# A decoder layer on one core: gate products and input additions move from VectorE to GpSimd, and VectorE weighs rows with the scalar form

## The chip, the core and the metric

One core of a Trainium2 chip runs the whole program. It has five engines that each take their instructions in order and wait for one another by semaphores: TensorE (PE in the rows; PEld is its weight load), VectorE (DVE), ScalarE (ACT), GpSimd (POOL) and SyncE (SP), which here only issues transfers. The metric is the device time of one execution, in microseconds; the median of several is compared.

## What is computed

A decoder layer over 4 sequences of 1024 tokens with 256 features, in float32. Only the first of its three blocks is touched by the change. Cut to that:

```python
proj = einsum('btd,ed->bte', x, W_in)            # gate and value, 256 features each
g = sigmoid(gate)
v = conv(val, conv_w, 5 taps along time) + conv_b
h = tanh(a_param) * h + (g * v)[t]               # a scan along time, per feature
res = x + y @ W_out.T                            # y: all h
n1 = (res - mean) * rsqrt(var + eps) * ln_w + ln_b
x1 = layernorm(x + n1)                           # what the next block starts from
```

The second block is cross attention of x1 with a GRU cell, three iterations over the sequences in two pairs; the third routes each token to one of eight scaled experts. Each ends in a normalisation.

## The kernel before

The first block goes through the sequences b = 0 to 3 one behind the other, each in two halves of features, c = 0 and 1, of 128 partitions by 1024 tokens. The order of every engine's instructions is written out by hand, and the four sequences overlap in it.

Feature-major part. TensorE projects (`project`, L1118). ScalarE copies the values out of PSUM, makes the first of five taps with the bias, and the sigmoid of the gate (`values`, L525). VectorE adds the other four taps, each one operation of 128x1024 with a scalar per partition (`tap_step`, L1626, at L1631). The result, `cvs`, is multiplied by the gate: for c = 0 on GpSimd (`gate_product`, L957, signal `gated_half`), for c = 1 on VectorE, inside `scan` (L1646, signal `gated`). `scan` then runs the recurrence (L1649) and writes the result over the gates.

Token-major part. TensorE multiplies by `w_out` (`output`, L1135), in halves of four tiles of 128 tokens. VectorE adds the input (`residual`, L1660), takes bn_stats (L1664) and aggregates (L1668). GpSimd meanwhile adds `ln_b` to the input rows in place (`add_bias`, L949). ScalarE turns variances into roots (`window`, L545, which waits for the aggregated statistics that it reads) and VectorE forms the offsets (`offsets`, L1674). ScalarE normalises (`first_rows`, L558). Then VectorE's `second` (L1697) does for each half j of a sequence: multiply by `ln_w` (L1702), add the input with the bias (L1705), bn_stats (L1708), and at the end aggregate (L1712). ScalarE normalises once more (`second_rows`, L564), TensorE transposes (`transposes`, L1151), and ScalarE copies the result out twice (`new_slots`, L622). For sequences 0 and 1 TensorE's `low_parts` (L1172) and ScalarE's `low_slots` (L633) make a second, low part from it.

Orders that matter. VectorE, from L1761 on: taps of (1, 0), residual(0), taps of (1, 1), second(0), scan(1, 0), scan(1, 1), taps of (2, 0), residual(1), and so on with b one higher; first_tops and first_weights, the first steps of the attention, stand around scan(3, 1). ScalarE (L662 to L713): values(3, 1), window(2), new_slots(0), row_roots(1), low_slots(0), second_rows(1), window(3), ..., first_rows(2), new_slots(1). TensorE (L1302 to L1306): transposes(0), the first half of output(2), low_parts(0), the second half of output(2), transposes(1). GpSimd (L979 to L988): gate_product(b), then add_bias. SyncE loads the rows of sequence 2 over those of sequence 0 once its additions are done (L422, `add_done`).

The first unit of the GRU cell on TensorE starts at about 150 us; from there on the program is a series of such units (L1435).

Of the kernel before, what the change touches and what calls it, by code (L numbers as in the profile page):

```python
# [5 lines left out]
ALU = mybir.AluOpType  # L6
# [9 lines left out]
P = 128  # L16
# [4 lines left out]
B = 4  # L21
# [6 lines left out]
def decoder_layer(nc, x, xT, ctxT, vecs, w_inT, w_outT, wq, wkT, wvT, wihT, whhT, gateT, expertT,  # L28
                  lnw, lnb, ident_in, order_in, out, x1_dram):
    TOK, D = x.shape  # L30
    M = ctxT.shape[1] // B
    T = TOK // B
    C = D // P
# [39 lines left out]
    with root:  # L73
# [5 lines left out]
        def sem(name):  # L79
            return root.enter_context(nc.semaphore(name))  # L80
# [60 lines left out]
        tap_act, conv = sem("tap_act"), sem("conv")  # L141
        gated, gated_half, scanned = sem("gated"), sem("gated_half"), sem("scanned")
        out_mm, res_done, xb_done = sem("out_mm"), sem("res_done"), sem("xb_done")
# [265 lines left out]
        def tiles(j):  # L409
            return slice(j * TJ, (j + 1) * TJ)  # L410

        with nc.Block() as block:
# [535 lines left out]
            def _(pool):  # L948
# [7 lines left out]

                def gate_product(b):  # L957

                    n = C * b
                    pool.wait_ge(gate_ev, J * n + J)  # L960
                    pool.wait_ge(conv, TAPS * (n + 1))
                    pool.tensor_tensor(cvs[b % 2][:, 0, :], cvs[b % 2][:, 0, :], gates[:, b % 2, 0, :],
                                       ALU.mult).then_inc(gated_half, 1)

# [13 lines left out]
                pool.memset(pad[:, D + 1:ROW].bitcast(I32), SKIP).then_inc(pad_set, 1)  # L978
                gate_product(0)  # L979
                pool.wait_ge(consts_in, 80)  # L980
                gate_product(1)
                scale_context()
                add_bias(0)
                gate_product(2)
                add_bias(1)
                gate_product(3)
                add_bias(2)
                add_bias(3)  # L988

# [635 lines left out]
            def _(dve):  # L1625
# [9 lines left out]
                def taps(b, c):  # L1635
                    for i in range(TAPS):
                        tap_step(b, c, i)

                def scan(b, c):
                    n = C * b + c  # L1640
                    if c == 0:
                        dve.wait_ge(gated_half, b + 1)
                    else:
                        dve.wait_ge(gate_ev, J * n + J)
                        dve.wait_ge(conv, TAPS * (n + 1))
                        dve.tensor_tensor(cvs[b % 2][:, c, :], cvs[b % 2][:, c, :], gates[:, b % 2, c, :],  # L1646
                                          ALU.mult).then_inc(gated, 1)
                        dve.wait_ge(gated, b + 1)
                    dve.tensor_tensor_scan(out=gates[:, b % 2, c, :], data0=acol[:, c:c + 1].broadcast_to([P, T]),  # L1649
                                           data1=cvs[b % 2][:, c, :], initial=0.0, op0=ALU.mult,  # L1650
                                           op1=ALU.add).then_inc(scanned, 1)
# [44 lines left out]

                def second(b, lo=0, hi=J):  # L1697
                    for j in range(lo, hi):
                        part = res[:, b % 2, tiles(j), :]
                        weight = lw[:].rearrange("p (a d) -> p a d", a=1).broadcast_to([P, TJ, D])  # L1700
                        dve.wait_ge(n1_done, NT * b + TJ * (j + 1))
                        dve.tensor_tensor(part, part, weight, ALU.mult).then_inc(mul_done, 1)  # L1702
                        dve.wait_ge(mul_done, J * b + j + 1)
                        dve.wait_ge(xb_done, H2 * b + H2 // J * (j + 1))
                        dve.tensor_tensor(part, part, xts[b][:, j], ALU.add).then_inc(add_done, TJ)  # L1705
                        dve.wait_ge(add_done, NT * b + TJ * (j + 1))
                        for t in range(j * TJ, (j + 1) * TJ):
                            dve.bn_stats(st6[:, t, :], res[:, b % 2, t, :]).then_inc(bn2, 1)  # L1708
                    if hi == J:
                        dve.wait_ge(bn2, NT * (b + 1))  # L1710
                        for t in range(NT):
                            dve.bn_aggr(mvs[:, 1, t, :], st6[:, t, :]).then_inc(agg2, 1)  # L1712

                def hidden_parts():
# [55 lines left out]
                for i in range(1, TAPS):  # L1770
                    tap_step(1, 1, i)
                second(0)
                scan(1, 0)
                scan(1, 1)
                taps(2, 0)
                residual(1)
                tap_step(2, 1, 0)
                offsets(1)
                for i in range(1, TAPS):
                    tap_step(2, 1, i)  # L1780
                second(1)
                scan(2, 0)
                scan(2, 1)
                taps(3, 0)
                offsets(2)
                residual(2)
                tap_step(3, 1, 0)
                offsets(3)
                for i in range(1, TAPS):
                    tap_step(3, 1, i)  # L1790
                second(2)
                scan(3, 0)
                offsets(4)
                first_tops()
                scan(3, 1)
# [4 lines left out]
                first_attention(0)  # L1800
                second(3, 0, 1)

# [307 lines left out]
                candidate(0, 0)  # L2110
                second(3, 1, 2)
                offsets(6)
# [230 lines left out]
```

## Time and profile before

| | |
|---|---|
| median of 3 runs | 564.3 us (564.14 to 565.32) |
| the profiled execution | 565.15 us, its span 563.4 us |
| busy: PE, PEld | 509.6 us (90%), 368.2 us (65%) |
| busy: DVE, ACT, POOL | 437.1 us (78%), 344.0 us (61%), 251.0 us (45%) |

Busy shares are means over the whole span. A timeline row reads: start in us from the start of the span, duration in us, engine, line of the code, operation, output <- inputs, their shapes, how many of them stand in the row, and in brackets the idle time of the engine ahead of it with what ended it. A duration runs from when the instruction was let go to its end, so it can hold time in which it could not proceed.

### The profile page before, as it was taken

To read this page: it belongs to the slowest core of one execution; us is meant where nothing else is said; L and a number is where in the kernel's file an instruction comes from. 1 tells how busy PE (TensorE), PEld (TensorE's weight loads), DVE (VectorE), ACT (ScalarE), POOL (GpSimd) and SP (SyncE) were. 2 spreads that over 40 slices of the span, in tenths; PEclk is the share of its full clock that TensorE was granted. 3 is DMA by queue.
4 is the path that set the end of the run, shared out by engine and by line. 5 is a ranking of instruction groups with operands and counts; after the bars stand their busy time and mean duration, and the time that the engine had idled before them with its cause. 6 is when DMAs were issued, how large, how long until landed. Compare 5 with 4: busy or idle time off the path is not lost.

```text
span 563.4 us, 7293 instructions
## 1 busy us (share of the span) xinstructions
PE 509.6 (90%) x2190; PEld 368.2 (65%) x2190; DVE 437.1 (78%) x793; ACT 344.0 (61%) x608; POOL 251.0 (45%) x217
## 2 busy tenths in 40 slices
PE   6999986979779988999999999999988999997990
PEld 2465552745657666588768867885876788875770
DVE  2999999997798687869868985995776667866880
ACT  3557539786697564667467666755666565565451
POOL 0223050501223258536845555482445077476674
PEclk9999999989799999999999999999998999989995
DMA  8960202120022050000000000002112064366541
GB/s 286 323 189 2 75 1 74 74 75 2 0 76 76 1 151 1 0 2 0 2 0 1 0 1 0 2 1 76 38 37 76 1 247 138 108 186 184 157 145 33
DMA packets 28101, 39.98 MB, mean 71 GB/s; under 512 B 7421, under 2 KB 19838, under 8 KB 27776
## 3 DMA queue, kind: packets, MB, share of 16 engines
q1 hardware_dynamic: 24656, 31.10, 18.0%
q0 software_dynamic: 3408, 8.43, 4.1%
q8 instruction: 18, 0.29, 0.2%
q14 instruction: 19, 0.16, 0.1%
HBM read 25.70 MB, written 16.83 MB: 75 GB/s over the span
## 4 chain that ended last, share of the span: by engine, by line
PE 53%; DVE 7%; issue 5%; POOL 3%; ACT 3%; POOLq 0%; DVEq 0%; ACTq 0%
PE psum L1451 38%; PE psum L1541 6%; PE psum L1248 3%; PE psum L1387 2%; PE psum L1333 1%; PE psum L1512 1%; POOL gru L998 1%; DVE gru L1871 1%; DVE slots_full L1873 1%; POOL slots_lo L1013 1%; PE psum L1411 1%; PE psum L1397 1%; PE psum L1345 1%; ACT out_tile L807 1%; DVE gru L1844 1%
## 5 line engine op out<-in xcount | busy, mean ns | idle before, releaser
L1451 PE MATMUL psum<-slots_hi,w_hh 128*128 128x512 f32 x560 | 181.1, 405 | 6.2 <-DVE gru L1844 6.2
L1451 PEld LDWEIGHTS psum<-slots_hi,w_hh 128*128 128x128 f32 x560 | 103.8, 190 | 33.4 <-DVE gru L1844 7.5
L998 POOL TENSOR_TENSOR gru<-slots_full,gru 128x512 f32<-128x512 f32 x43 | 65.9, 1532 | 116.9 <-ACT gru L751 116.9
L1451 PE MATMUL psum<-slots_lo,w_hh 128*128 128x512 f32 x280 | 112.1, 400 | 0.0
L1451 PE MATMUL psum<-at,v_ih_pair 128*128 128x512 f32 x288 | 92.5, 406 | 3.1 <-DVE at L1750 3.1
L751 ACT ACTIVATE gru<-gru,vec 128x512 f32<-128x512 f32 x48 | 34.7, 723 | 60.4 <-DVE gru L1851 60.3
L1451 PEld LDWEIGHTS psum<-at,v_ih_pair 128*128 128x128 f32 x288 | 54.6, 193 | 19.7 <-DVE at L1750 3.4
L1844 DVE SCALAR_TENSOR_TENSOR gru<-psum,vec,gru 128x512 f32<-128x512 f32 x48 | 35.9, 747 | 39.6 <-PE psum L1451 32.7
L1131 PE MATMUL psum<-early_hi,w_in 128*128 128x512 f32 x128 | 57.8, 611 | 5.4 <-DMA early_hi<-in_xT 5.3
L1451 PEld LDWEIGHTS psum<-slots_lo,w_hh 128*128 128x128 f32 x280 | 53.3, 190 | 12.8
L1131 PEld LDWEIGHTS psum<-early_hi,w_in 128*128 128x128 f32 x128 | 24.7, 196 | 36.2 <-issue 34.0
L1871 DVE TENSOR_TENSOR gru<-gru 128x512 f32<-128x512 f32 x47 | 42.5, 904 | 6.4 <-ACT gru L758 3.0
L1013 POOL TENSOR_TENSOR slots_lo<-slots_full,slots_hi 128x512 fp32r<-128x512 f32 x32 | 46.7, 1458 | 0.6 <-DVE slots_hi L1897 0.6
L745 ACT ACTIVATE gru<-psum,brz 128x512 f32<-128x512 f32 x48 | 32.8, 682 | 23.2 <-PE psum L1451 23.2
L1541 PE MATMUL psum<-slots_full,w_tile 128*128 x156 | 44.8, 412 | 1.5 <-DVE w_tile L2073 1.3
L1036 POOL DMA_INDIRECT out<-out_tile,out_index x39 | 38.0, 973 | 15.7 <-ACT out_tile L807 7.7
L1873 DVE TENSOR_TENSOR slots_full<-gru 128x512 f32<-128x512 f32 x47 | 43.3, 922 | 1.6
L1028 POOL DMA_INDIRECT sorted_rows<-row_block,dest x32 | 32.6, 1019 | 18.9 <-ACT row_block L774 10.0
L1851 DVE TENSOR_TENSOR gru<-psum,gru 128x512 f32<-128x512 f32 x48 | 33.2, 691 | 7.6 <-PE psum L1451 6.0
L1007 POOL TENSOR_TENSOR ss_block<-sq_block 128x512 f32<-128x512 f32 x16 | 22.3, 1394 | 37.6 <-ACT sq_block L766 33.9
L758 ACT ACTIVATE gru<-psum,brz 128x512 f32<-128x512 f32 x48 | 32.6, 679 | 1.3 <-PE psum L1451 1.1
L1541 PEld LDWEIGHTS psum<-slots_full,w_tile 128*128 128x128 f32 x156 | 27.3, 195 | 8.6 <-issue 4.0
(249 smaller groups left out, 886.4 us busy)
## 6 DMA issues: line engine op xcount, KB each, us to landing
gathered<-sorted_rows SPq DMA_DIRECT2D x39, 129.0 KB, 2.7
x_scratch<-slots_full SPq DMA_DIRECT2D x8, 512.0 KB, 3.0
x_block<-x_scratch SPq DMA_DIRECT2D x8, 512.0 KB, 4.2
early_hi<-in_xT SPq DMA_DIRECT2D x3, 1024.0 KB, 6.2
x_tm<-in_x SPq DMA_DIRECT2D x4, 512.0 KB, 6.8
slots_full<-expert_plus SPq DMA_DIRECT2D x1, 2048.0 KB, 9.9
sorted_rows<-gru SPq DMA_DIRECT2D x1, 1032.0 KB, 11.9
early_hi<-in_xT SPq DMA_DIRECT2D x2, 512.0 KB, 5.2
```

The source lines that it names most:

```text
L745: act.activation(X(u), psum[:, R_B + u % 2, :], ACT.Sigmoid, bias=brz[:, c, 0:1]).then_inc(r_act, 1)
L751: act.activation(X(u), X(u), ACT.Tanh, bias=col(c, V_BIH + 2)).then_inc(n_act, 1)
L998: pool.tensor_tensor(DF(u), full[:, c, seq(k, h), blk(j)], X(u), ALU.subtract).then_inc(d_pool, 1)
L1013: last = pool.tensor_tensor(slots[1][:, c, b, blk(j)], full[:, c, b, blk(j)], slots[0][:, c, b, blk(j)].bitcast(F32), ALU.subtract)
L1036: pool.indirect_dma_start(out[:], bass.IndirectOffsetOnAxis(oidx[:, g % 4, t:t + 1], 0), og[:, i % (4 * TG), :], None, bounds_check=TOK - ...
L1131: last = pe.matmul(psum[:, bank + j, :], wi[:, k, at_col:at_col + P], xF[b % 2][:, k, cols_of(j)], start=k == 0, stop=k == C - 1)
L1451: last = pe.matmul(psum[:, bank, :], w, d, start=start and i == 0, stop=stop and i == len(pairs) - 1, skip_group_check=begun or late)
L1541: last = pe.matmul(expert_out(i), wT[:, i % TG, c, :], ew[:, c, bass.ds(off, D)], start=c == 0, stop=c == C - 1)
L1844: dve.scalar_tensor_tensor(out=X(u), in0=psum[:, HN_B, :], scalar=col(c, V_BHH + 2), in1=X(u), op0=ALU.add, op1=ALU.mult).then_inc(t_dve, 1)
L1851: dve.tensor_tensor(X(u), psum[:, XN_B, :], X(u), ALU.add).then_inc(t2_dve, 1)
L1871: dve.tensor_tensor(Z(u), Z(u), DF(u), ALU.mult).then_inc(e_dve, 1)
L1873: dve.tensor_tensor(full[:, c, seq(k, h), blk(j)], X(u), Z(u), ALU.add).then_inc(s_dve, 1)
```

## The change

GpSimd makes all eight gate products; `scan` on VectorE no longer multiplies and waits for `gated`, which now counts them. For sequences 0 to 2, `second` is taken apart: VectorE multiplies by `ln_w` (`weigh`), GpSimd adds the input (`add_input`), VectorE takes the statistics (`second_statistics`). For sequences 0 and 1, GpSimd's addition also waits until both scans of the next sequence are done, and VectorE's statistics stand behind the taps of the sequence after that. Sequence 3 stays on VectorE (`last_second`). VectorE's multiplication by `ln_w`, and the addition of the input that it keeps, become `scalar_tensor_tensor` with the scalar 1.0. `offsets(4)` moves behind `first_tops`.

```diff
@@ gpsimd
-                def gate_product(b):
-                    n = C * b
+                def gate_product(b, c):
+                    n = C * b + c
                     pool.wait_ge(gate_ev, J * n + J)
                     pool.wait_ge(conv, TAPS * (n + 1))
-                    pool.tensor_tensor(cvs[b % 2][:, 0, :], cvs[b % 2][:, 0, :], gates[:, b % 2, 0, :],
-                                       ALU.mult).then_inc(gated_half, 1)
+                    pool.tensor_tensor(cvs[b % 2][:, c, :], cvs[b % 2][:, c, :], gates[:, b % 2, c, :],
+                                       ALU.mult).then_inc(gated, 1)
+
+                def add_input(b, j):
+                    part = res[:, b % 2, tiles(j), :]
+                    pool.wait_ge(mul_done, J * b + j + 1)
+                    pool.wait_ge(xb_done, H2 * b + H2 // J * (j + 1))
+                    if b < B - 2:
+                        pool.wait_ge(scanned, C * (b + 2))
+                    pool.tensor_tensor(part, part, xts[b][:, j], ALU.add).then_inc(add_done, TJ)
...
-                gate_product(0)
+                gate_product(0, 0)
+                gate_product(0, 1)
                 pool.wait_ge(consts_in, 80)
-                gate_product(1)
+                gate_product(1, 0)
                 scale_context()
-                add_bias(0)
-                gate_product(2)
-                add_bias(1)
-                gate_product(3)
-                add_bias(2)
-                add_bias(3)
+                for b in range(B - 1):
+                    add_bias(b)
+                    gate_product(b + 1, 1)
+                    for j in range(J):
+                        add_input(b, j)
+                    if b + 2 < B:
+                        gate_product(b + 2, 0)
+                add_bias(B - 1)
@@ vector
                 def scan(b, c):
                     n = C * b + c
-                    if c == 0:
-                        dve.wait_ge(gated_half, b + 1)
-                    else:
-                        dve.wait_ge(gate_ev, J * n + J)
-                        dve.wait_ge(conv, TAPS * (n + 1))
-                        dve.tensor_tensor(cvs[b % 2][:, c, :], cvs[b % 2][:, c, :], gates[:, b % 2, c, :],
-                                          ALU.mult).then_inc(gated, 1)
-                        dve.wait_ge(gated, b + 1)
+                    dve.wait_ge(gated, n + 1)
...
-                def second(b, lo=0, hi=J):
...
+                def weigh(b, j):
+                    part = res[:, b % 2, tiles(j), :]
+                    weight = lw[:].rearrange("p (a d) -> p a d", a=1).broadcast_to([P, TJ, D])
+                    dve.wait_ge(n1_done, NT * b + TJ * (j + 1))
+                    dve.scalar_tensor_tensor(out=part, in0=part, scalar=1.0, in1=weight, op0=ALU.mult,
+                                             op1=ALU.mult).then_inc(mul_done, 1)
+
+                def second_statistics(b, j):
+                    dve.wait_ge(add_done, NT * b + TJ * (j + 1))
+                    for t in range(j * TJ, (j + 1) * TJ):
+                        dve.bn_stats(st6[:, t, :], res[:, b % 2, t, :]).then_inc(bn2, 1)
+                    if j == J - 1:
+                        dve.wait_ge(bn2, NT * (b + 1))
+                        for t in range(NT):
+                            dve.bn_aggr(mvs[:, 1, t, :], st6[:, t, :]).then_inc(agg2, 1)
+
+                def last_second(j):
+                    b = B - 1
+                    part = res[:, b % 2, tiles(j), :]
+                    weigh(b, j)
+                    dve.wait_ge(mul_done, J * b + j + 1)
+                    dve.wait_ge(xb_done, H2 * b + H2 // J * (j + 1))
+                    dve.scalar_tensor_tensor(out=part, in0=part, scalar=1.0, in1=xts[b][:, j], op0=ALU.mult,
+                                             op1=ALU.add).then_inc(add_done, TJ)
+                    second_statistics(b, j)
@@ vector, the order
-                second(1)
+                weigh(1, 0)
+                weigh(1, 1)
                 scan(2, 0)
                 scan(2, 1)
                 taps(3, 0)
+                second_statistics(1, 0)
+                second_statistics(1, 1)
                 offsets(2)
                 residual(2)
                 tap_step(3, 1, 0)
                 offsets(3)
                 for i in range(1, TAPS):
                     tap_step(3, 1, i)
-                second(2)
+                weigh(2, 0)
+                weigh(2, 1)
                 scan(3, 0)
+                second_statistics(2, 0)
+                second_statistics(2, 1)
+                first_tops()
                 offsets(4)
-                first_tops()
                 scan(3, 1)
```

## Rows read from the trace of the kernel before

**Rows 1.** One stretch of 34 us: length, then busy us of each engine
```profile
72.00:106.00 34.00, 28.90 (x94) 17.72 (x94) 32.69 (x57) 23.85 (x46) 8.94 (x6) 0.95 0.18 62
```
**Rows 2.** The chain of waits: start, us, what
```profile
157.53 2.16 DVE res L1705
159.71 1.42 DVE st L1708 x4
161.15 0.65 DVE mvs L1712 x8
```
**Rows 3.** Timelines of VectorE and GpSimd in sequence 0
```profile
19.73 1.28 DVE L1631 SCALAR_TENSOR_TENSOR early_lo<-early_lo,vec 128x1024 f32<-128x1024 f32 x1
21.11 3.19 DVE L1631 SCALAR_TENSOR_TENSOR early_lo<-early_lo,vec 128x1024 f32<-128x1024 f32 x1
19.78 3.45 POOL L962 TENSOR_TENSOR early_lo<-early_lo,gates 128x1024 f32<-128x1024 f32 x1 [18.36 <-DVE early_lo L1631]
```
**Rows 4.** Timelines of GpSimd and VectorE; last, a group of instructions (busy, mean ns)
```profile
103.75 2.37 POOL L962 TENSOR_TENSOR slots_full<-slots_full,gates 128x1024 f32<-128x1024 f32 x1 [25.07 <-DVE slots_full L1631]
103.79 2.35 DVE L1687 TENSOR_TENSOR rrs<-rrs,rss 128x8 f32<-128x8 f32 x1
162.40 0.17 DVE L1683 SCALAR_TENSOR_TENSOR nms<-mvs,rss 128x8 f32<-128x8 f32 x1 [0.61 <-ACT rss L556]
L1664 DVE BATCH_NORM_STATS2 st<-res 128x6 f32<-128x256 f32 x32 | 12.0, 418 | 0.5
```
**Rows 5.** Timeline of VectorE: scans, an addition, a gate product, a multiplication
```profile
27.00 2.28 DVE L1649 TENSOR_TENSOR_SCAN gates<-acol,early_lo 128x1024 f32<-128x1024 f32 x1
30.44 2.29 DVE L1649 TENSOR_TENSOR_SCAN gates<-acol,early_lo 128x1024 f32<-128x1024 f32 x1
53.10 1.23 DVE L1705 TENSOR_TENSOR res<-res,x_tm 128x1024 f32<-128x1024 f32 x1
62.42 1.20 DVE L1646 TENSOR_TENSOR slots_full<-slots_full,gates 128x1024 f32<-128x1024 f32 x1
118.18 1.23 DVE L1702 TENSOR_TENSOR res<-res,ln_w 128x1024 f32<-128x1024 f32 x1
```
**Rows 6.** Timeline of VectorE in residual(2)
```profile
106.07 0.68 DVE L1660 TENSOR_TENSOR res<-psum,x_tm 128x512 f32<-128x512 f32 x1
108.89 0.69 DVE L1660 TENSOR_TENSOR res<-psum,x_tm 128x512 f32<-128x512 f32 x1
```
**Rows 7.** Timeline of ScalarE from window(2) to first_rows(2)
```profile
98.94 0.30 ACT L554 ACTIVATE rss<-mvs,epsc 128x8 f32<-128x8 f32 x1
102.74 0.66 ACT L631 ACTIVATE slots_hi<-psum 128x512 fp32r<-128x512 f32 x1
106.18 0.30 ACT L573 ACTIVATE rrs<-rrs,epsc 128x8 f32<-128x8 f32 x1 [2.79 <-DVE rrs L1687]
108.54 4.04 ACT L567 ACTIVATE res<-res,nms,rss 128x256 f32<-128x256 f32 x8
116.08 4.03 ACT L561 ACTIVATE res<-res,nms,rss 128x256 f32<-128x256 f32 x8
```
**Rows 8.** Timelines of TensorE and VectorE: a half output and what waits for it
```profile
141.04 3.72 PE L1146 MATMUL psum<-w_out,gates 128*128 128x256 f32 x16
143.07 0.69 DVE L1660 TENSOR_TENSOR res<-psum,early_hi 128x512 f32<-128x512 f32 x1 [2.31 <-PE psum L1146]
```
**Rows 9.** Two stretches as in rows 1; behind POOL's stands the granted clock
```profile
97.60:101.00 3.40, 3.31 (x17) 3.32 (x18) 3.19 (x4) 3.34 (x8) 0.00 (x0) 0.55 0.00 0
110.40:113.00 2.60, 2.49 (x18) 1.78 (x17) 2.31 (x12) 2.37 (x6) 1.81 (x2) 1.00 0.00 0
```
**Rows 10.** Timeline of VectorE behind second(2)
```profile
126.64 2.25 DVE L1649 TENSOR_TENSOR_SCAN gates<-acol,slots_full 128x1024 f32<-128x1024 f32 x1
130.57 1.23 DVE L1728 CUSTOM_DVE_ANT_0 sc<-psum,inv 128x1024 f32<-128x1024 f32 x1 [1.30 <-PE psum L1248]
133.18 2.29 DVE L1649 TENSOR_TENSOR_SCAN gates<-acol,slots_full 128x1024 f32<-128x1024 f32 x1
```

More of the change, by code:

```diff
@@ L141, in decoder_layer @@
         tap_act, conv = sem("tap_act"), sem("conv")
-        gated, gated_half, scanned = sem("gated"), sem("gated_half"), sem("scanned")
+        gated, scanned = sem("gated"), sem("scanned")
         out_mm, res_done, xb_done = sem("out_mm"), sem("res_done"), sem("xb_done")
@@ L1695, in lows @@
                                           slots[0][:, :, b, tok_cols].bitcast(F32), ALU.subtract).then_inc(x1_lo, 1)
-                def second(b, lo=0, hi=J):
[L1698 to L1709, printed above, removed]
+                def weigh(b, j):
[9 more added lines that the diff above has]
+                    if j == J - 1:
                         dve.wait_ge(bn2, NT * (b + 1))
@@ L1771, in _ @@
                     tap_step(1, 1, i)
-                second(0)
+                weigh(0, 0)
+                weigh(0, 1)
                 scan(1, 0)
@@ L1775, in _ @@
                 taps(2, 0)
+                second_statistics(0, 0)
+                second_statistics(0, 1)
                 residual(1)
@@ L1800, in _ @@
                 first_attention(0)
-                second(3, 0, 1)
+                last_second(0)
                 def tops(f):
@@ L2110, in _ @@
                 candidate(0, 0)
-                second(3, 1, 2)
+                last_second(1)
                 offsets(6)
```

## The prediction

> **What bounds the kernel now.** I read the page first, then the busy time of each engine by stretch, then the chain of waits, then the timelines of single engines. The page has TensorE busy for most of the span, but that averages over two different stages. In the stage that the change touches (about 14 to 150 us: projection, taps, scan, output and both normalisations of the four sequences) VectorE works nearly without a gap: from 72 to 106 us it is busy for 32.69 of 34 us, TensorE for 28.90 and GpSimd for 8.94 [rows 1]. The chain of waits comes out of VectorE's own additions, L1705, at 157.5 us, and its statistics [rows 2]. So a microsecond more or less on VectorE ahead of that moves everything behind it, unless ScalarE or TensorE is the later one; GpSimd's idle time alone is worth nothing.
>
> **What two engines cost each other.** The one place where a large GpSimd product lies beside taps is in sequence 0. A tap runs from 19.73 to 21.01 at its usual 1.28 us. GpSimd's product is let go at 19.78 and takes 3.45 us, to 23.23; the next tap begins at 21.11 and takes 3.19 us [rows 3]. Undisturbed a product takes 2.37 us, and there a VectorE multiplication of only 8 columns (another of that size takes 0.17 us) takes 2.35 us, until the product has ended [rows 4]. The two engines take turns, whole instruction by whole instruction, whether VectorE's is the form with a scalar (the tap) or the plain one. Let in at 21.01, the product needs 2.22 us; VectorE pays 3.19 - 1.28 = **1.91 us for each GpSimd operation of 1024 columns that falls between two of its own with two operands in SBUF**. Operations with one operand there run on beside it: the 32 bn_stats of the residuals, among GpSimd's additions of the bias, have a mean of 0.418 us [rows 4].
>
> **The change, part by part.**
> Removed from VectorE, for each of sequences 0 to 2: one gate product, 1.20 us, and two additions of the input at 1.23 us, 3.66 us in all [rows 5]. Sequence 3 loses only its gate product, as its additions stay.
> The weighing in the form with a scalar is the same work in the tap's form: 1.28 against the multiplication's 1.23 us [rows 3, 5]. For sequences 0 to 2 the dependent wait between multiplication and addition goes, which hides those 0.05 us, so I count nothing; without that cover it would be 0.1 us a sequence, which I count for sequence 3.
> Sequence 0's second gate product can't start before the taps end, as the first scan does (27.00 to 29.28). No row shows a scan beside GpSimd's arithmetic. The bounds are a scan that shares nothing (GpSimd ends at 27.1 + 2.37 = 29.5) and one that keeps GpSimd out like a tap (29.28 + 2.22 = 31.5). A scan has two operands in SBUF as the tap has, the nearest row, so I take the latter: the second scan starts at 31.5, not 30.44 [rows 5], **+1.1 us**; by the other bound it is -0.9.
> The Trainium skill, "SBUF — State Buffer", section Who interferes with whom, says that a VectorE instruction with two SBUF inputs contends with a GpSimd instruction that reads SBUF, and that the later of the two blocks wholly. By it a scan would block too, which no run here has shown; with it the sum is the forecast, and without it the first rival.
> Sequence 0's later half, up to residual(1): GpSimd's product of sequence 1 falls beside the two weighings, and its two additions, held back until scan(1, 1), beside the four taps of sequence 2. Three turns at 1.91 are 5.73 us, less 3.66: **+2.1 us**. GpSimd itself has room: its two additions, with VectorE's turns between them, end before the fourth tap does, so the statistics behind the taps need not wait, and the next product falls beside bn_stats.
> Sequence 1's half is the same, +2.1, with two corrections. The product of sequence 3, which now stalls the 8-column multiplication for 2.35 - 0.17 = 2.18 us [rows 4], comes to lie beside bn_stats: -2.2. And offsets(2), whose roots have long been there now, follows straight behind the statistics that ScalarE takes them from: a wait like the 0.61 us at 162.40 [rows 4]. Together **+0.5 us**, so residual(2) begins at 106.07 + 3.6 = 109.7 [rows 6].
> **The new wait.** The statistics of sequence 1 end behind the taps of sequence 3 instead of ahead of two scans. Window 2 on ScalarE waits for them, and behind it on ScalarE's queue stand the copies of new_slots(0); TensorE's low_parts(0) wait for those, and behind low_parts(0) stands the second half of output(2). VectorE's statistics end at about 108.6; from window 2's first root to the end of the last copy it takes 98.94 to 103.40 = 4.46 us [rows 7], so to 113.1; a half output reaches VectorE 143.07 - 141.04 = 2.03 us after it starts [rows 8]: 115.1, and some 115.5 with the last low part and a TensorE that has idled (its granted clock was 0.55 behind the idle that ended at 97.6) [rows 9]. VectorE's own first two quarters would be through at 109.7 + (108.89 - 106.07) = 112.5 [rows 6]. **+3.0 us**, so +6.6 at the end of residual(2). ScalarE from 113.1 does roots and low halves, 106.18 to 108.54 = 2.36 us, then second_rows(1) from 115.5, 7.0 us later than the 108.54 of before; first_rows(2), begun at 116.08, moves by as much [rows 7], and weigh(2, 0) with it.
> **Sequence 2.** From 118.18 VectorE takes 8.46 us for second(2) and 2.2 for scan(3, 0), together some 10.6 [rows 5, 10]. Afterwards: 2.0 behind GpSimd's product, two weighings at 1.2, a turn of 1.9, the scan 2.2, 2.2 until the second addition is there, statistics 1.4 and aggregation 0.6 [rows 2]: 12.7 us. Of these 2.1 us more, 1.3 are the wait ahead of first_tops that there is now, and 0.45 are the three small operations of offsets(4), which move behind it: first_tops is 7.3 us later. The product ahead of scan(3, 1) is gone (-1.2), offsets(4) stands there (+0.5): scan(3, 1), at 133.18 now, is **6.6 us later** [rows 10]. What follows waits for that scan in both kernels and moves as it is; with sequence 3's 0.1 it is +6.7 us.
> The sum: 1.1 + 2.1 + 0.5 + 3.0 = 6.7; in sequence 2 ScalarE's path adds 0.4, first_tops 0.3, and the lost product with offsets(4) takes 0.7 back, so the rounded terms end at **+6.7 us**. The profiled execution took 565.15 us (span 563.4), 0.85 above the median of 564.3; it would become 571.85. Against the median: **571.0 us**.
> No DMA decides: the load of sequence 2's rows waits for the additions of sequence 0, which are done with taps(2, 0), a whole sequence ahead of residual(2); load_tm(3) and the saves behind it on SyncE's queue wait for later things anyway.
>
> **Rivals.**
> *Scans leave GpSimd alone.* For it: no row has the two together. Against it: the scan's operands. Sequence 0 then gives -0.9 for +1.1, and scan(3, 0) takes no turn, but first_tops then waits for the scores: 2.0 us less, 569.0 us.
> *The clock after the idle.* If TensorE, idle ahead of low_parts(0), falls to the lower of its two levels for output(2)'s half, transposes(1) and the value products, each loses what a piece of 16 transposes did: 3.3 us busy at a granted clock of 0.55, against 2.5 us at 1.00 [rows 9], so 3 x 0.8, and 573.4 us. For it: a new idle of the same kind; against it: the pieces behind it are short.
> *The form with a scalar runs beside GpSimd* (the other side). Place: the taps beside add_input, the weighings beside gate_product; it decides as soon as a GpSimd operation costs a tap less than 3.66 / 3 = 1.22 us. At no cost, sequence 0 gives 1.1 - 3.7 and sequence 1 -3.7 - 2.2 + 0.6, together -7.9 at residual(2); the new wait takes 2.6 back, and the product lost ahead of scan(3, 1) comes on top of ScalarE's -4.5: 559 us. Against it stands the tap of 3.19 us, which ends one tap's length behind the product.
> *It is absorbed:* the turns are paid, but ScalarE or TensorE was the later one at each hand-over: 564 to 565 us. Against it: VectorE idles for 1.3 of the 34 us of rows 1, so there is little to absorb it in.
>
> **How the numbers follow.** Forecast 0.50, scans free 0.20, the clock 0.15, the scalar form beside GpSimd 0.10, absorbed 0.05 (0.01 of it on the slow side of the bound). The range takes in the first three, with 1 to 2 us for hand-overs that I have rounded: 567.0 to 574.5. A difference of 0.2% (1.1 us) is about what a measurement of this kernel can tell from no change: faster 0.10, same 0.04, slower 0.86.
>
> **What would show it.** In the profile after: two taps of 3.2 us in each of taps(2, 0) and taps(3, 0); one weighing of each pair at over 3 us; the multiplication of 8 columns ahead of residual(2) back at 0.17; a VectorE wait of 2 to 3 us in residual(2) for L1146, and an idle of ScalarE of several us ahead of window 2; scan(0, 1) at 31.5. If the taps beside GpSimd take 1.3 us the forecast falls altogether; if scan(0, 1) starts at 29.6, the first rival holds.

## The result and the profile after

The changed kernel takes **572.92 us** (median of 9 runs, 571.48 to 574.52) against 564.23 us for the kernel before (10 runs, 561.89 to 565.32): a ratio of 1.0162, with a 95% interval of 1.0141 to 1.0182. It is slower, by some 9 us. The medians lie 8.7 us apart, where the forecast has 6.7. The profiled execution took 572.52 us (span 570.7), 7.37 us more than the 565.15 of the one before. The forecast was 571.0, with a range from 567.0 to 574.5.

Where the time came from is seen on VectorE first. It lost 12.2 us of work (four gate products at 1.20 us, six additions at 1.23) and is as busy as it was: 437.0 us, against 437.1. This is the page's line of the engines (busy us, share of the span, instructions).

```profile
PE 511.5 (90%) x2190; PEld 368.6 (65%) x2190; DVE 437.0 (77%) x783; ACT 343.5 (60%) x608; POOL 284.1 (50%) x227
```

And these are its groups of instructions for taps and weighings (behind the count: busy us, mean ns of one, idle time ahead).

```profile
L1642 DVE SCALAR_TENSOR_TENSOR early_lo<-early_lo,vec 128x1024 f32<-128x1024 f32 x16 | 25.2, 1578 | 2.5 <-ACT early_lo L536 1.4
L1642 DVE SCALAR_TENSOR_TENSOR slots_full<-early_lo,vec,slots_full 128x1024 f32<-128x1024 f32 x16 | 24.9, 1557 | 1.1
L1705 DVE SCALAR_TENSOR_TENSOR res<-res,ln_w 128x1024 f32<-128x1024 f32 x8 | 15.8, 2001 | 1.0 <-ACT res L561 1.0
```

The 32 taps took 44.2 us before and take 50.1 now; the eight weighings took 9.7 and take 15.8. That is 12.0 us more on operations that did not change in size. The stretch of [rows 1] shows the same from the other side: GpSimd went from 8.94 to 16.03 us, and VectorE stays nearly as full.

```profile
72.00:106.00 34.00, 27.02 (x78) 16.73 (x79) 31.36 (x50) 19.43 (x36) 16.03 (x9) 0.85 0.11 34
```

Now single operations: the timelines of VectorE and GpSimd in sequence 0 and at the taps of sequence 2, which answer to [rows 3, 5].

```profile
26.59 2.28 DVE L1653 TENSOR_TENSOR_SCAN gates<-acol,early_lo 128x1024 f32<-128x1024 f32 x1
31.05 2.29 DVE L1653 TENSOR_TENSOR_SCAN gates<-acol,early_lo 128x1024 f32<-128x1024 f32 x1 [2.18 <-POOL early_lo L961]
52.37 4.51 DVE L1705 SCALAR_TENSOR_TENSOR res<-res,ln_w 128x1024 f32<-128x1024 f32 x2
70.36 2.70 DVE L1711 BATCH_NORM_STATS2 st<-res 128x6 f32<-128x256 f32 x8
73.65 0.66 DVE L1664 TENSOR_TENSOR res<-psum,slots_full 128x512 f32<-128x512 f32 x1
...
26.81 4.21 POOL L961 TENSOR_TENSOR early_lo<-early_lo,gates 128x1024 f32<-128x1024 f32 x1 [5.39 <-DVE early_lo L1642]
52.60 3.21 POOL L961 TENSOR_TENSOR slots_full<-slots_full,gates 128x1024 f32<-128x1024 f32 x1 [4.14 <-DVE slots_full L1642]
61.44 6.53 POOL L971 TENSOR_TENSOR res<-res,x_tm 128x1024 f32<-128x1024 f32 x2 [5.63 <-DVE gates L1653]
```

GpSimd's product is let go 0.22 us after the scan has begun and takes 4.21 us where an undisturbed one takes 2.37 [rows 4]: the scan keeps it out until 28.87. Two weighings take 4.51 us in place of 2.4. The four taps of sequence 2, 5.42 us before, take 9.24 (61.20 to 70.44, a row of four): two turns of 1.91.

Then VectorE in residual(2), and ScalarE and TensorE ahead of its second half, which answer to [rows 6, 7, 8].

```profile
109.44 0.17 DVE L1687 SCALAR_TENSOR_TENSOR nms<-mvs,rss 128x8 f32<-128x8 f32 x1 [0.61 <-ACT rss L556]
109.72 0.17 DVE L1691 TENSOR_TENSOR rrs<-rrs,rss 128x8 f32<-128x8 f32 x1
109.83 0.69 DVE L1664 TENSOR_TENSOR res<-psum,x_tm 128x512 f32<-128x512 f32 x1
116.93 0.69 DVE L1664 TENSOR_TENSOR res<-psum,x_tm 128x512 f32<-128x512 f32 x1 [4.24 <-PE psum L1157]
120.73 1.25 DVE L1642 SCALAR_TENSOR_TENSOR slots_full<-early_lo,vec,slots_full 128x1024 f32<-128x1024 f32 x1
...
108.87 0.30 ACT L554 ACTIVATE rss<-mvs,epsc 128x8 f32<-128x8 f32 x1 [6.58 <-DVE mvs L1715]
112.66 0.66 ACT L631 ACTIVATE slots_hi<-psum 128x512 fp32r<-128x512 f32 x1
115.55 4.04 ACT L567 ACTIVATE res<-res,nms,rss 128x256 f32<-128x256 f32 x8
...
66.73 3.62 PE L1157 MATMUL psum<-w_out,gates 128*128 128x256 f32 x16
74.36 5.41 PE L1157 MATMUL psum<-w_out,gates 128*128 128x256 f32 x16 [4.02 <-DVE res L1664]
110.44 0.50 PE L1187 MATMUL psum<-slots_hi,neg 128*128 128x512 f32 x1 [1.66 <-ACT slots_hi L631]
113.37 0.79 PE L1187 MATMUL psum<-slots_hi,neg 128*128 128x512 f32 x1 [0.37 <-ACT slots_hi L631]
113.96 4.65 PE L1157 MATMUL psum<-w_out,gates 128*128 128x256 f32 x16
```

The chain is to be read from ScalarE: it has nothing to do for 6.58 us, until VectorE's statistics are there, and only then makes the copies. TensorE's low parts wait for the copies, and the half output behind them starts at 113.96. VectorE, done with its first two quarters at 112.7, waits 4.24 us. The last rows show something else: the same half output takes 3.62 us in one place, and 4.65 and 5.41 us behind stretches in which TensorE had little or nothing to do. Here are those stretches; the granted clock of TensorE, as a share of full speed, stands behind POOL's busy time.

```profile
74.40:79.70 5.30, 5.30 (x17) 4.38 (x18) 3.48 (x8) 0.00 (x0) 3.78 (x3) 0.68 0.02 3
109.00:114.00 5.00, 2.23 (x5) 1.09 (x6) 3.14 (x9) 4.94 (x13) 2.55 (x2) 0.86 0.28 105
114.00:119.00 5.00, 5.00 (x23) 4.24 (x21) 1.79 (x4) 5.00 (x12) 1.27 (x1) 0.79 0.28 105
```

At the end of the stage, VectorE's scan(3, 1) against the 133.18 of [rows 10]:

```profile
140.82 2.29 DVE L1653 TENSOR_TENSOR_SCAN gates<-acol,slots_full 128x1024 f32<-128x1024 f32 x1
```

It is 7.64 us later, and so is the first unit of the GRU cell on TensorE (157.81, from 150.17). From that unit to the end both executions take about the same, 412.9 and 413.2 us of span. That last figure varies from profile to profile by some 3 us (410.1 to 413.2 in the runs below, with the same instructions in it), so in the experiments the early stage is compared by scan(3, 1), and the time by the medians. scan(3, 1) has a scatter of its own: ahead of it first_tops waits for TensorE's scores (the matmuls of L1248 in the kernel before), which took 3.65 us in some profiles, these two among them, and 5.2 to 5.4 in others.

### The profile page after: what moved, and what is told of

It is laid out like the page before. It is cut to its first block, busy times and chain, and to the rows that moved or that the text cites. A ratio compares the mean times of both kernels' runs of the same rounds, so it can differ in the third digit from the quotient of the medians.

```text
span 570.7 us, 7297 instructions
## 1 busy us (share of the span) xinstructions
PE 511.5 (90%) x2190; PEld 368.6 (65%) x2190; DVE 437.0 (77%) x783; ACT 343.5 (60%) x608; POOL 284.1 (50%) x227
## 4 chain that ended last, share of the span: by engine, by line
PE 46%; DVE 10%; issue 7%; POOL 3%; ACT 2%; DMA 1%; POOLq 0%; SPq 0%; DVEq 0%; ACTq 0%
PE psum L1462 32%; PE psum L1552 6%; PE psum L1259 3%; PE psum L1344 1%; PE psum L1523 1%; DVE gru L1893 1%; PE psum L1398 1%; DVE slots_full L1895 1%; POOL gru L1009 1%; DVE gru L1866 1%; POOL sorted_rows L1039 1%; DVE gru L1873 1%; DVE slots_lo L1698 1%; POOL slots_lo L1024 1%; PE psum L1356 1%
## 5 line engine op out<-in xcount | busy, mean ns | idle before, releaser
L745 ACT ACTIVATE gru<-psum,brz 128x512 f32<-128x512 f32 x48 | 32.7, 681 | 23.3 <-PE psum L1462 23.3
L1047 POOL DMA_INDIRECT out<-out_tile,out_index x39 | 38.1, 977 | 15.8 <-issue 7.6
L1157 PE MATMUL psum<-w_out,gates 128*128 128x256 f32 x128 | 32.5, 413 | 4.7 <-DVE res L1664 4.0
L1157 PEld LDWEIGHTS psum<-w_out,gates 128*128 128x128 f32 x128 | 26.6, 211 | 10.5 <-DVE res L1664 4.4
```

What stands on the lines that cost most here:

```text
L1047: pool.indirect_dma_start(out[:], bass.IndirectOffsetOnAxis(oidx[:, g % 4, t:t + 1], 0), og[:, i % (4 * TG), :], None, bounds_check=TOK - ...
L1157: last = pe.matmul(psum[:, OB + q % 2, (t % 2) * D:(t % 2 + 1) * D], gates[:, b % 2, k, t * P:(t + 1) * P], wo[:, k, :], start=k == 0, sto ...
```

## The experiments

**Only the sizes of the operations, or their form?** First the form with a scalar was taken out of the changed kernel, then it was put alone into the kernel before.

```diff
-                    dve.scalar_tensor_tensor(out=part, in0=part, scalar=1.0, in1=weight, op0=ALU.mult,
-                                             op1=ALU.mult).then_inc(mul_done, 1)
+                    dve.tensor_tensor(part, part, weight, ALU.mult).then_inc(mul_done, 1)
```

(and the same for the additions of sequence 3)

> The changed kernel with its ten weighings and additions that stay on VectorE put back into the plain two-operand form. Theory (VectorE and GpSimd take turns by whole instructions whenever both read two operands, or GpSimd reads, in SBUF; the form does not matter): the second weighing of each pair still takes 3.1 to 3.2 us, its undisturbed length goes from 1.28 to 1.22, and the time stays within 0.2% of the changed kernel's 572.9 us. Rival (the form decides): if the scalar form lets GpSimd through sooner or costs more, the weighings beside gate_product change by over 0.5 us each and the time moves by 1.5 us or more, in either direction.

Measured: 573.31 us, ratio 1.0147 (1.0115 to 1.0180). The pair of weighings takes 4.53 us, with 4.51 in the changed kernel:

```profile
52.62 4.53 DVE L1705 TENSOR_TENSOR res<-res,ln_w 128x1024 f32<-128x1024 f32 x2
```

> The kernel before, with nothing changed but the form of the weighing and of the addition of the input: both in the form with a scalar. Theory (the form by itself is worth nothing): 1.28 us in place of 1.23 us for each of 14 operations of 1024 columns, of which the dependent wait hides a part; 564.3 to 564.9 us, within 0.2% of the kernel before. Rival (the form is slower or faster by itself): a time more than 0.2% away, with the operations at under 1.1 or over 1.35 us.

Its edit is the one above the other way round, in `second` of the kernel before (16 operations, not 14). Measured: 565.29 us against 564.1, ratio 1.0011 (0.9982 to 1.0041). A weighing takes 1.22 us and an addition 1.23. So the form by itself is worth nothing that these runs can tell, and it does not let VectorE past GpSimd either.

**Is it GpSimd's reading?** In the changed kernel the additions of the input on GpSimd were replaced by operations that only write: one iota of 384 columns for each, and in a second kernel two of 1024 columns, so that VectorE has as many neighbours. Both kernels leave out the additions of the input for sequences 0 to 2.

```diff
-                    pool.tensor_tensor(part, part, xts[b][:, j], ALU.add).then_inc(add_done, TJ)
+                    flat = part.rearrange("p t d -> p (t d)")
+                    pool.iota(flat, [[1, TJ * D]], base=0, channel_multiplier=1,
+                              allow_small_or_imprecise_dtypes=True).then_inc(filled, 1)
+                    pool.wait_ge(filled, J * b + j + 1)
+                    pool.iota(flat, [[1, TJ * D]], base=0, channel_multiplier=1,
+                              allow_small_or_imprecise_dtypes=True).then_inc(add_done, TJ)
```

> The changed kernel with GpSimd's six additions of the input left out; in the place of each stands an iota of 384 columns into the same rows, some 2 us by the 0.74 us of 128 columns, that writes SBUF and reads nothing. Waits and signals are the same. Theory (turns come from GpSimd's reading through what VectorE reads its second operand through): the taps of (2, 0) and (3, 0) go back to 5.4 us from 9.24 though GpSimd is as busy beside them, the scan of (3, 0) is not held up, and residual(1) begins 3.8 us earlier. Time some 564 to 567 us. Rival (whatever GpSimd does in SBUF holds VectorE, reading or writing): the taps stay at 8 to 9 us and the time at 571 to 573.

> As the kernel with one short iota in the place of each addition (whose iotas took 0.44 us only), but with two of 1024 columns each, about 2.2 us together, so that GpSimd is busy beside the taps for as long as with the addition, writing SBUF and reading none of it. The six additions of the input are left out. Theory (turns come from GpSimd's reading): taps(2, 0) and taps(3, 0) still take 5.4 us, the scan of (3, 0) 2.3 us. Rival (whatever GpSimd does in SBUF holds VectorE): taps of 2 us and more where an iota runs, taps(2, 0) at 8 to 9 us.

Measured, one execution of each: 561.08 and 561.52 us, less than the 564 to 567 that I had expected of the first: there residual(1) takes 6.5 us in place of 8.2 too, and the waits for TensorE in residual(2) are 1.22 and 1.42 us in place of 4.24. Timelines of VectorE and GpSimd with the long iotas:

```profile
60.91 5.43 DVE L1647 SCALAR_TENSOR_TENSOR early_lo<-early_lo,vec 128x1024 f32<-128x1024 f32 x4
120.09 2.28 DVE L1658 TENSOR_TENSOR_SCAN gates<-acol,slots_full 128x1024 f32<-128x1024 f32 x1
...
61.15 0.99 POOL L972 IOTA res<- 128x1024 f32 x1 [5.63 <-DVE gates L1658]
64.33 0.98 POOL L975 IOTA res<- 128x1024 f32 x1
120.52 0.98 POOL L975 IOTA res<- 128x1024 f32 x1 [0.50 <-POOL res L972]
```

Four iotas run between 61.15 and 65.31, under the four taps, and these take the 5.43 us of taps that have no neighbour; in the changed kernel they took 9.24. The scan at 120.09 takes 2.28 beside two more. So neither a busy GpSimd nor its writing holds VectorE; what is left of the addition is its reading of SBUF. This is what the Trainium skill, "SBUF — State Buffer", section Who interferes with whom, states of a GpSimd instruction that only writes, and the rows agree.

**The two moves one at a time.** All gate products on GpSimd with `second` as before, and the additions on GpSimd with the second gate products as before (both edits, against the changed kernel, are the change without its other half; GpSimd's order is shown, first for the gate products alone).

```diff
                 for b in range(B - 1):
                     add_bias(b)
                     gate_product(b + 1, 1)
-                    for j in range(J):
-                        add_input(b, j)
```

And for the additions alone:

```diff
-                gate_product(0, 1)
...
-                    gate_product(b + 1, 1)
                     for j in range(J):
                         add_input(b, j)
```

> One part alone: GpSimd makes all eight gate products, while the second normalisation stays wholly on VectorE in the old place and the plain form. Theory: sequence 0 pays 1.0 us at its second scan; in sequences 1, 2 and 3 a product beside the multiplication and addition of the sequence before costs a turn of 1.9 us and saves 1.2: +1.0 + 3 x 0.7 = +3.1 us, 567.3 us. Rival (the gate products are a gain, the additions the whole loss): -1.2 us for each of sequences 1 to 3, 561 to 564 us.

> The other part alone: GpSimd adds the input for sequences 0 to 2, with the statistics in their new places, while the second gate product of each sequence stays on VectorE ahead of its scan. Theory: per sequence two turns at 1.9 less two additions at 1.23 = +1.4 us; at sequence 1 less 2.2 (the 8-column multiplication goes free) plus 0.6 (wait for the roots); then the new wait in residual(2) of 3 to 4 us: +5 to +6 us in all, 570 us. Rival (the additions are cheap, the gate products are the loss): within 1 us of the kernel before.

Measured: gate products alone 565.78 us, ratio 1.0021 (1.0002 to 1.0039); additions alone 568.1 us, ratio 1.0054 (1.0025 to 1.0082). Rows of VectorE and TensorE in the first kernel, then of VectorE in the second:

```profile
53.68 3.21 DVE L1698 TENSOR_TENSOR res<-res,x_tm 128x1024 f32<-128x1024 f32 x1
137.42 2.28 DVE L1642 TENSOR_TENSOR_SCAN gates<-acol,slots_full 128x1024 f32<-128x1024 f32 x1
...
73.23 5.32 PE L1146 MATMUL psum<-w_out,gates 128*128 128x256 f32 x16 [2.22 <-DVE res L1653]
```

```profile
58.80 9.25 DVE L1640 SCALAR_TENSOR_TENSOR early_lo<-early_lo,vec 128x1024 f32<-128x1024 f32 x4
113.80 0.69 DVE L1669 TENSOR_TENSOR res<-psum,x_tm 128x512 f32<-128x512 f32 x1 [4.41 <-PE psum L1155]
139.56 2.29 DVE L1658 TENSOR_TENSOR_SCAN gates<-acol,slots_full 128x1024 f32<-128x1024 f32 x1
```

Each part slows the kernel by itself. Turns are in both: the addition that meets a gate product takes 3.21 us and not 1.23, and the four taps that meet two additions 9.25 and not 5.42. But most of either loss lies elsewhere. With the gate products alone scan(3, 1) comes 4.2 us later (137.42 against 133.18). Of these, 1.3 us are there when residual(1) starts (72.50 against 71.20); 1.6 and 1.7 more arise inside residual(1) and residual(2), where TensorE's second half takes 5.32 and 5.38 us at a granted clock of 0.68, in place of 3.72 and 3.69 at 1.00, and VectorE waits for it. With the additions alone scan(3, 1) comes 6.4 us later, residual(1) takes 1.7 us more and residual(2) 4.7. The new wait, here 4.41 us, belongs to the additions, whose statistics stand behind the taps.

By the ratios the first part costs 1.2 us (0.21%) and the second 3.0, where I had expected 3.1 and 5 to 6. Why the medians show less is not settled. The first profile's own execution took 567.8 us, 2.0 above its median, at a mean granted clock of 0.963; seven of the ten had 0.969 and took 565.0 to 566.6, so the low clock in the residuals need not have been in all of them. The program behind the first GRU unit took 2.2 us less in that profile than in the one of before (411.0 against 413.2).

**The new wait.** The copies were put ahead of the window that waits for VectorE's statistics.

```diff
                 values(3, 1)
+                new_slots(0)
                 window(2)
-                new_slots(0)
                 row_roots(1)
```

> The changed kernel with new_slots(0) ahead of window(2) on ScalarE, nothing else. Theory (part of the loss is a new wait: copies that stand behind window 2 in ScalarE's queue hold TensorE's low_parts(0) and with it the second half of output(2)): VectorE's wait of 4.24 us in residual(2) falls to under 0.5, weigh(2, 0) comes 3 to 4 us earlier, the time falls to 569 to 570 us. Rival (the wait is TensorE's low clock, or VectorE's turns alone set the path): the wait stays above 2 us, or goes and comes back in front of weigh(2, 0), and the time stays above 571.5.

Measured: 568.1 us (6 runs, 566.1 to 570.24), ratio 1.0075 (1.0049 to 1.0100), so 4.8 us below the changed kernel and 0.9 below the 569 that I had expected at best. The first quarter of the second half in VectorE's residual(2):

```profile
113.23 0.69 DVE L1664 TENSOR_TENSOR res<-psum,x_tm 128x512 f32<-128x512 f32 x1
```

The wait of 4.24 us is gone (113.23 stands without one), although residual(2) began 0.56 us later. What queues behind window 2 was the cause, and it is worth about half of the loss: 4.8 of the 8.7 us between the medians, 3.6 of the 7.64 at scan(3, 1), which stands at 137.24 here. The turns stay.

**Why that wait was 4.24 us and not 3.** TensorE's transposes of sequence 0 were made twice in the changed kernel, the second time in the idle stretch ahead of the low parts (warm_transposes(0) is transposes(0) without its signals).

```diff
-                transposes(0)
+                warm_transposes(0)
                 output(2, 0, TJ)
+                transposes(0)
                 low_parts(0)
                 output(2, TJ, NT)
```

> The changed kernel, with transposes(0) made twice on TensorE: once where it was, ahead of output(2)'s first half, and once behind it, so that TensorE has some 2.5 us of work in the stretch from 108.8 to 113.9 us in which it did almost nothing. The values are the same. Theory (the wait in residual(2) was 4.24 us and not 3.0 because TensorE, after its idle, was granted a lower clock for the second half of output(2)): that half takes 3.7 to 4.0 us in place of 4.65, at a granted clock of 0.9 to 1.00 in place of 0.79, VectorE's first quarter from it comes 2.0 to 2.3 us after the half has started in place of 2.97, the wait is 3.2 to 3.6 us, and the time falls by 0.5 to 1.0 us against the changed kernel, to some 572. Rival (the half is slow for another reason, such as its bank or its weights): the half stays at 4.6 us, and the time stays or grows by the delay of the copies, up to 1 us.

Measured: 572.51 us (6 runs), ratio 1.0152 (1.0116 to 1.0188). Timelines of TensorE and VectorE in the kernel with the repeated transposes:

```profile
108.11 1.91 PE L1178 MATMUL psum<-ident,res 128*128 128x128 f32 x16
113.84 3.62 PE L1157 MATMUL psum<-w_out,gates 128*128 128x256 f32 x16
...
115.77 0.69 DVE L1685 TENSOR_TENSOR res<-psum,x_tm 128x512 f32<-128x512 f32 x1 [2.79 <-PE psum L1157]
119.57 1.25 DVE L1663 SCALAR_TENSOR_TENSOR slots_full<-early_lo,vec,slots_full 128x1024 f32<-128x1024 f32 x1
```

The stretch behind the idle, with the granted clock behind POOL's busy time, in the same kernel:

```profile
114.00:119.00 5.00, 4.95 (x29) 4.03 (x27) 2.89 (x6) 5.00 (x11) 2.00 (x2) 1.00 0.28 105
```

The half starts at the same time as in the changed kernel (113.84 against 113.96) and takes 3.62 us in place of 4.65, at a granted clock of 1.00 in place of 0.79; VectorE has its first quarter 1.93 us after the start, not 2.97, and the wait is 2.79 us. So more work for TensorE took some 1.2 us off VectorE's path there (119.57 against 120.73), and 0.9 us are left of it at scan(3, 1) (139.94) and at the first GRU unit (156.92). The medians, 572.51 and 572.92, can't show so little: what it is worth in the whole time stays open. Nor is 4.24 us a fixed size: in the profile of the plain form, behind the same queue, the half took 5.97 us at a granted clock of 0.51 (from 114 to 119 us), the lower of its two levels nearly throughout, and VectorE waited 4.92 and 0.88 us.

**A version that pays.** The rows leave one place where GpSimd's product is cheap: beside VectorE's bn_stats, which have one operand. Starting from the kernel before, the second gate products of sequences 1 to 3 go to GpSimd in two halves of 512 columns, each let go by an addition of `second`, behind which the bn_stats stand. Then, on top of it, offsets(2) one tap earlier, to spare the multiplication of 8 columns that stalls for 2.35 us [rows 4].

```diff
+                def second_product(b):
...
+                    for j in range(J):
+                        pool.wait_ge(add_done, NT * (b - 1) + TJ * (j + 1))
+                        pool.tensor_tensor(cvs[b % 2][:, 1, cols_of(j)], cvs[b % 2][:, 1, cols_of(j)],
+                                           gates[:, b % 2, 1, cols_of(j)], ALU.mult).then_inc(gated, 1)
...
                 add_bias(0)
+                second_product(1)
```

The second kernel's further edit, in VectorE's order:

```diff
-                taps(3, 0)
+                for i in range(TAPS - 1):
+                    tap_step(3, 0, i)
                 offsets(2)
+                tap_step(3, 0, TAPS - 1)
```

> Not the change but what its cause points to: the kernel before, with the second gate products of sequences 1 to 3 on GpSimd in two halves of 512 columns, each let go when VectorE starts four bn_stats of the second normalisation (1.3 us, one operand in SBUF). Theory: GpSimd's 1.27 us lie beside work that shares nothing, so each sequence saves VectorE its 1.2 us: 3.6 us earlier at scan(3, 1), 561 us. Rival (a moved product always costs a turn, or another engine is late by then): no faster than the kernel before, 564 to 566 us.

> As the kernel with the products in halves, and also offsets(2) one tap earlier, ahead of the last tap of (3, 0), so that its 8-column multiplication no longer falls beside GpSimd's product of sequence 3. Theory: a further 2.2 us off VectorE ahead of residual(2), as far as TensorE and ScalarE follow: 559 to 561 us. Rival (the stall hides in a wait for TensorE): the same as with the halves alone.

Measured: 561.28 us, ratio **0.9951** (0.9927 to 0.9974), and 561.95 us, ratio 0.9969 (0.9942 to 0.9995). The first beats both kernels. Its timelines of VectorE and GpSimd:

```profile
54.61 1.41 DVE L1722 BATCH_NORM_STATS2 st<-res 128x6 f32<-128x256 f32 x4
55.94 1.21 DVE L1716 TENSOR_TENSOR res<-res,ln_w 128x1024 f32<-128x1024 f32 x1
60.49 4.44 DVE L1663 TENSOR_TENSOR_SCAN gates<-acol,slots_full 128x1024 f32<-128x1024 f32 x2
129.61 2.28 DVE L1663 TENSOR_TENSOR_SCAN gates<-acol,slots_full 128x1024 f32<-128x1024 f32 x1
...
54.75 1.28 POOL L971 TENSOR_TENSOR slots_full<-slots_full,gates 128x512 f32<-128x512 f32 x1 [7.89 <-DVE res L1719]
```

The half product ends at 56.03, 0.09 us into the next weighing, which keeps its 1.21 us, and the two scans follow each other without a product between them. scan(3, 1) comes 3.57 us earlier than the 133.18 of [rows 10], about three products at 1.20 us. In the second kernel the multiplication takes 0.17 us again, but then residual(2) waits for TensorE:

```profile
100.16 0.17 DVE L1701 TENSOR_TENSOR rrs<-rrs,rss 128x8 f32<-128x8 f32 x1
102.14 0.69 DVE L1674 TENSOR_TENSOR res<-psum,x_tm 128x512 f32<-128x512 f32 x1 [0.62 <-PE psum L1158]
106.42 0.69 DVE L1674 TENSOR_TENSOR res<-psum,x_tm 128x512 f32<-128x512 f32 x1 [1.17 <-PE psum L1158]
```

0.62 and 1.17 us take most of the 2.2 that were freed: residual(2) ends 0.19 us earlier than in the first kernel. The stall of that small operation lay under TensorE's work, as the rival has it, and the 559 to 561 us that I had expected did not come. At scan(3, 1) the second kernel is even 1.26 us behind the first (130.87), for another reason. TensorE's scores, in the first kernel and then in the second:

```profile
124.47 3.65 PE L1260 MATMUL psum<-slots_full,fold 128*64 128x512 f32 x16 [1.48 <-ACT slots_lo L638]
```

```profile
124.15 5.23 PE L1260 MATMUL psum<-slots_full,fold 128*64 128x512 f32 x16 [1.48 <-ACT slots_lo L638]
```

Behind the same idle of 1.48 us they ran at a granted clock of 1.00 in one profile and 0.69 in the other, and first_tops waited 2.88 us for them, not 1.31. The two medians, 0.7 us apart, don't tell the kernels apart.

## Why the prediction held, and where it did not

The range held the time; the direction and the order of events came out as forecast, the sum only because misses of both signs partly cancelled. Step by step, in the two profiled executions (forecast, then measured):

| step | forecast | measured | from |
|---|---|---|---|
| second scan of sequence 0 | +1.1 | +0.6 | 30.44 to 31.05; the first scan came 0.41 earlier, so +1.0 from it |
| on to residual(1) | +2.1 | +1.8 | 71.20 to 73.65, less the 0.6 |
| residual(1) itself | 0 | +1.7 | 71.20 to 77.77 before, 73.65 to 81.88 after |
| sequence 1's half, to residual(2) | +0.5 | -0.35 | 28.30 before, 27.95 after |
| residual(2), the new wait | +3.0 | +4.3 | 106.07 to 112.69 before, 109.83 to 120.73 after |
| on to scan(3, 1) | 0 | -0.4 | 20.49 before, 20.09 after |
| the rest | +0.1 | -0.3 | 7.37 in all, less the 7.64 at scan(3, 1) |
| sum | +6.7 | +7.4 | |

Of the 7.64 us at scan(3, 1), 2.1 arose in the steps with the turns, net of the work that was saved there, and 5.9 in residual(1) and residual(2), where VectorE waits for TensorE. By the medians the change costs 8.7 us, 1.3 more than in these two executions; that difference can't be put down to a step. It brings the time, 572.92, nearer to the 573.4 of the clock rival than to the 571.0 of the forecast.

**Turns of 1.91 us** held in each place named: 3.2 us for one weighing of a pair, 9.24 for four taps, the 8-column multiplication back at 0.17, and a wait of 0.61 for the roots. That the scan takes turns, taken from its operands against the first rival, held too: 2.18 us of wait ahead of scan(0, 1). Since scan(3, 0) took 4.48 us, the rival of free scans is out. So is the scalar form beside GpSimd.

**The new wait** was the mis-sized term. Its chain through window 2, the copies and the low parts is what the copies-first run took away, but "some 115.5 with the last low part and a TensorE that has idled" came out at 116.93, and +3.0 as +4.3. I had named the clock as a rival, for three pieces. Two of them did not slow down (transposes(1) took 1.91 us where it had taken 2.65, the first value products 2.75 both times); the half output, for which VectorE waits, took 4.65 us where it had taken 3.69. The run with repeated transposes shows this as the cause of about 1.2 us on VectorE's path.

**residual(1)** was counted at nothing, and cost 1.7 us. The step that failed is "sequence 0's later half, up to residual(1)", which ended its reckoning there; the clock rival, too, looked only at the idle ahead of low_parts(0). VectorE comes to residual(1) 2.45 us later, while TensorE's first half of output(1) is done only 0.5 us later. The second half waits for VectorE's first addition there, and in the kernel before it stood like this:

```profile
71.94 3.72 PE L1146 MATMUL psum<-w_out,gates 128*128 128x256 f32 x16 [2.13 <-DVE res L1660]
```

TensorE's idle time grows from 2.13 to 4.02 us, the half takes 5.41 us in place of 3.72, and VectorE waits 1.03 and 0.82 us for it. I take the clock (0.68 in that stretch, 1.00 before) for the cause, as in residual(2), but no run changed the clock in this place. The length of the idle alone is not the reason: with the gate products alone it was 2.22 us, hardly more than before, and the half took 5.32 us. Behind residual(1), the first tap of (2, 1) met no GpSimd operation any more and took 1.25 us instead of 1.99. That is most of why sequence 1's half came out 0.85 below its term, and residual(2) began at 109.83 with 109.7 forecast: misses of opposite sign.

**Behind residual(2)** the terms nearly held: second_rows(1) moved by the 7.0 us forecast, first_tops to 139.16, 8.6 later with 7.3 forecast, of which the longer wait is 1.3. Of the 8.0 us at the end of residual(2) 7.64 were left at scan(3, 1): the wait of 1.30 us ahead of first_tops was used up, as the forecast had counted, and what was added in sequence 2 nearly made up for it.

## What to carry to other kernels

Before work goes from VectorE to GpSimd, ask what VectorE runs beside it: against operations with two operands in SBUF (taps, additions, scans) a GpSimd operation that reads costs VectorE's path more (1.91 us a piece here) than the work it took away (1.2 us); against bn_stats it costs next to nothing (eight of them took 2.70 us in the changed kernel with a whole gate product of 2.34 us beside them), and there the move paid. The Trainium skill, "Perfetto Trace Analysis", section Optimizing Scalar/DVE Operations, says that moving operations between these two might not help; here it did one and the other, by place. And when a statistic moves back in one engine's order, look at what stands behind its reader on the reader's queue: that was about half of the loss.

## What the runs showed of the hardware that was not expected

TensorE's work behind an idle stretch of a few microseconds ran at a low granted clock in some places and at the full one in others, and the length of the idle did not tell which. After 4.02 us without work a half output took 5.41 us at a granted clock of 0.68, and after five microseconds with little more than four low parts 4.65 us at 0.79, against 3.62 us at 1.00. But behind 2.13 us of idle it took 3.72 us in the kernel before, behind 2.22 and 1.90 us 5.32 and 5.38 us with the gate products alone, and behind the same 1.48 us the scores took 3.65 us in one kernel and 5.23 in the other. What decides between them is not shown by these runs. In the changed kernel the low parts themselves went from 0.50 to 0.79 us. Filling the gap ahead of them with useless transposes brought the half output back to 3.62 us, so that added work shortened the wait behind it from 4.24 to 2.79 us. And GpSimd's iotas of 1024 columns, 0.99 us each, ran under taps and scans at no cost to either.
